# Headed attentions take in their norms, their weights are fetched a stage earlier, and GpSimd does every second tile of those norms

## The diff under test

- Both headed attentions normalise and turn their tokens inside their own stage, in groups of four tiles: VectorE takes the even tiles, GpSimd the odd ones. TensorE mixes the turning with keys, values and queries, and starts the scores of tiles 0 and 1 before all queries are done.
- The statistics that the layer 1 attention needs are made by VectorE in the quantised feed-forward's tile loop, with the inverse deviation on GpSimd. In the headed attention's tile loop VectorE also takes the output's statistics, which the feed-forward part after it uses (in layer 3 nothing uses them).
- Layer 1's attention weights are fetched in the quantised feed-forward, and the weights of the feed-forward and of the self attention's projections in the headed attention, on the queue that brings its bias tiles.
- ScalarE copies the values out of PSUM and GpSimd masks them and adds their bias; the stage of `bo` goes, and GpSimd adds it in the attention's stage.
- An expert layer issues the reading back of `x` in four parts and doesn't wait; the norm after it waits part by part.
- ScalarE runs a one-element function at the start of two stages.

```diff
             for t in range(NT):
+                if arrivals is not None and t % 4 == 0:
+                    dve.wait_ge(arrivals[t // 4], 16 * core.reloads)
                 dve.bn_stats(stats[:, t, :], src[:, t, :]).then_inc(stats_done, 1)
             for t in range(NT):
...
+        @block.sync
+        def _(sp):
+            fetch(sp)
...
+            pool.wait_ge(half_set, 1)
+            for t in range(NT):
+                pool.wait_ge(out_moments, t + 1)
+                pool.tensor_scalar(core.rstd[:, t:t + 1], core.moments[:, t, 1:2], EPS, None, ALU.add).then_inc(eps_done, 1)
+                pool.wait_ge(eps_done, t + 1)
+                pool.tensor_tensor(core.rstd[:, t:t + 1], core.rstd[:, t:t + 1], core.half[:], ALU.pow)
         @block.vector
         def _(dve):
@@ -554,6 +571,10 @@
                     round_hidden(t + 4)
                 dve.wait_ge(y_mm, t + 1)
                 dve.scalar_tensor_tensor(x[:, t, :], ps[:, 4 + t % 4, 0:D], hs[:, 3:4], x[:, t, :], ALU.mult, ALU.add).then_inc(y_sb, 1)
+                dve.wait_ge(y_sb, t + 1)
+                dve.bn_stats(core.stats[:, t, :], x[:, t, :]).then_inc(out_stats, 1)
+                dve.wait_ge(out_stats, t + 1)
+                dve.bn_aggr(core.moments[:, t, :], core.stats[:, t, :]).then_inc(out_moments, 1)
         @block.tensor
...
+    def fetch(self, sp):
+        fetch = self.loads.fetch
+        fetch(sp, "wk", self.wkT.rearrange("(k p) d -> p k d", p=P))
+        fetch(sp, "wv", self.wvT.rearrange("(k p) d -> p k d", p=P))
...
+        fetch(sp, "wq", self.wqT.rearrange("(k p) d -> p k d", p=P))
...
+        fetch(sp, "wo", self.woT.rearrange("(k p) d -> p k d", p=P))
...
         @block.sync
         def _(sp):
-            w.wait(sp)
             if bias is not None:
                 for t in range(NT):
+                    if t == 3:
+                        fetch(sp)
                     if t >= 3:
                         sp.wait_ge(s_sb, t - 2)
                     sp.dma_start(bt[:, t % 3, :, :], bias[t]).then_inc(bias_in[t % 3], 16)
@@ -671,6 +729,43 @@
                 pool.tensor_copy(ctx_main[:, k], by_batch[:, k, :, 0:MAIN].unsqueeze(2).broadcast_to([P, BATCH, 2, MAIN])).then_inc(ctx_done, 1)
                 pool.tensor_copy(ctx_rest[:, k], by_batch[:, k, :, MAIN:KEYS].unsqueeze(2).broadcast_to([P, BATCH, 8, REST])).then_inc(ctx_done, 1)
             pool.memset(v_main[:], 0.0).then_inc(zeros_done, 1)
+            pool.wait_ge(zeros_done, 1)
+            def normed_tokens(g):
+                for t in (4 * g + 1, 4 * g + 3):
+                    pool.tensor_scalar(xn[:, t, :], x[:, t, :], moments[:, t, 0:1], rstd[:, t:t + 1], ALU.subtract, ALU.mult).then_inc(normed_odd, 1)
+            if arrivals is not None:
+                for g in range(NCH):
+                    own = slice(4 * g, 4 * g + 4)
+                    pool.wait_ge(moments_done, 4 * g + 4)
+                    pool.tensor_scalar(rstd[:, own], moments[:, own, 1], EPS, None, ALU.add).then_inc(eps_done, 1)
+                    pool.wait_ge(eps_done, g + 1)
+                    pool.tensor_tensor(rstd[:, own], rstd[:, own], half[:].broadcast_to([P, 4]), ALU.pow).then_inc(rstd_done, 1)
+                pool.wait_ge(rstd_done, NCH)
+            for g in range(NCH):
+                normed_tokens(g)
+            pool.wait_ge(normed_odd, NT // 2)
+            w.wait(pool)
+            for b in range(BATCH):
+                pool.wait_ge(v_raw, 3 * b + 3)
+                if b:
+                    pool.wait_ge(v_sb, 3 if projection_bias else 1)
+                if projection_bias:
+                    for h in range(2):
+                        rows = slice(h * MAIN, (h + 1) * MAIN)
+                        own = v_main[rows, b, :, h, :]
+                        pool.tensor_tensor(own, own, bv_bc[rows].rearrange("p (j h d) -> p j h d", h=2, d=DK)[:, :, h, :], ALU.add).then_inc(v_sb, 1)
+                        pool.wait_ge(v_sb, 3 * b + h + 1)
+                    own = v_rest[:, b].rearrange("p g h d -> p (g h d)")
+                    pool.tensor_tensor(own, own, bv_bc[0:8 * REST], ALU.add).then_inc(v_summed, 1)
+                    pool.wait_ge(v_summed, b + 1)
+                own = v_rest[:, b]
+                pool.tensor_tensor(own, own, rest_of[:].unsqueeze(1).unsqueeze(3).broadcast_to([8 * REST, 2, 8, DK]), ALU.mult).then_inc(v_sb, 1)
+            if projection_bias:
+                pool.wait_ge(normed, NT // 2)
+                pool.wait_ge(v_sb, 3 * BATCH)
+                pool.tensor_tensor(out[:], out[:], w["bo"][:].unsqueeze(1).broadcast_to([P, NT, D]), ALU.add).then_inc(biased, 1)
             def below_maximum(t):
                 pool.wait_ge(max_done, t + 1)
...
+            def limits():
+                if bias is None:
+                    link(dve.tensor_scalar(bt[:], mt[:], -3e38, 3e38, ALU.mult, ALU.add))
+                    link(dve.scalar_tensor_tensor(bt[:], mt[:], NEG, bt[:], ALU.mult, ALU.add))
+            def normed_tokens(g):
+                if arrivals is not None:
+                    dve.wait_ge(rstd_done, g + 1)
+                for t in (4 * g, 4 * g + 2):
+                    dve.tensor_scalar(xn[:, t, :], x[:, t, :], moments[:, t, 0:1], rstd[:, t:t + 1], ALU.subtract, ALU.mult).then_inc(normed, 1)
+            def tokens_turned(g):
+                dve.wait_ge(xT_mm, 2 * g + 2)
+                dve.tensor_copy(xnT[:, 1, g * CH:(g + 1) * CH], ps[:, 5, :]).then_inc(xT_dve, 1)
+            def statistics(g):
+                for t in range(4 * g, 4 * g + 4):
+                    if t % 4 == 0:
+                        dve.wait_ge(arrivals[g], 16 * core.reloads)
+                    dve.bn_stats(stats[:, t, :], x[:, t, :]).then_inc(stats_done, 1)
+                for t in range(4 * g, 4 * g + 4):
+                    dve.wait_ge(stats_done, t + 1)
+                    dve.bn_aggr(moments[:, t, :], stats[:, t, :]).then_inc(moments_done, 1)
             def scores(t):
...
+            def output_statistics(t):
+                dve.wait_ge(y_sb, t + 1)
+                dve.bn_stats(stats[:, t, :], out[:, t, :]).then_inc(out_stats, 1)
+            def output_moments(t):
+                dve.wait_ge(out_stats, t + 1)
+                dve.bn_aggr(moments[:, t, :], stats[:, t, :])
+            if arrivals is not None:
+                for g in range(NCH):
+                    statistics(g)
+            normed_tokens(0)
+            normed_tokens(1)
+            tokens_turned(0)
+            normed_tokens(2)
+            block_keys()
+            tokens_turned(1)
+            limits()
+            normed_tokens(3)
+            tokens_turned(2)
             scores(0)
             maxima(0)
+            tokens_turned(3)
             scores(1)
             maxima(1)
+            if projection_bias:
+                dve.wait_ge(biased, 1)
+            dve.wait_ge(normed, NT // 2)
+            dve.wait_ge(normed_odd, NT // 2)
             for t in range(NT):
                 if t + 2 < NT:
                     scores(t + 2)
@@ -791,22 +912,54 @@
                     normalise(t - 1)
                 if t + 2 < NT:
                     maxima(t + 2)
+                if t >= 2:
+                    output_statistics(t - 2)
                 reciprocals(t)
+                if t >= 2:
+                    output_moments(t - 2)
                 if t:
                     add_projection(t - 1)
             normalise(NT - 1)
+            output_statistics(NT - 2)
+            output_moments(NT - 2)
             add_projection(NT - 1)
+            output_statistics(NT - 1)
+            output_moments(NT - 1)
         @block.scalar
         def _(act):
+            def tokens_turned(g):
+                act.wait_ge(xT_mm, 2 * g + 1)
+                act.copy(xnT[:, 0, g * CH:(g + 1) * CH], ps[:, 4, :]).then_inc(xT_act, 1)
+            def queries(c):
+                for k in range(KD):
+                    act.wait_ge(q_mm, KD * c + k + 1)
+                    out_, in_ = qT[:, k, c * CH:(c + 1) * CH], ps[:, 6 + k, :]
+                    if projection_bias:
+                        act.activation(out_, in_, ACT.Identity, bias=bqT[:, k:k + 1]).then_inc(q_sb, 1)
+                    else:
+                        act.copy(out_, in_).then_inc(q_sb, 1)
+            def values(b):
+                act.wait_ge(kv_mm, 2 + b)
+                act.wait_ge(zeros_done, 1)
+                for h in range(2):
+                    rows = slice(h * MAIN, (h + 1) * MAIN)
+                    act.copy(v_main[rows, b, :, h, :], ps[rows, 2 + b, 0:D].rearrange("p (j h d) -> p j h d", h=2, d=DK)[:, :, h, :]).then_inc(v_raw, 1)
+                act.copy(v_rest[:, b].rearrange("p g h d -> p (g h d)"), ps[0:8 * REST, 2 + b, D:2 * D]).then_inc(v_raw, 1)
+            act.activation(warm[:], half[:], ACT.Exp)
+            tokens_turned(0)
             w.wait(act)
-            for n in range(KD * NCH):
-                act.wait_ge(q_mm, n + 1)
```

(183 more changed lines are left out.)

147 lines of the change are left out of this document (76 added, 71 removed).

## What the kernel has to compute

```python
x = x + L0_xattn(norm(x), ctx)         # softmax over the queries
x = x + L0_ffn(norm(x))                # quantised weights and activations
x = x + L1_xattn(norm(x), ctx, bias)   # below
x = x + L1_ffn(norm(x))                # norm, self attention, norm, 8 experts (top 2)
x = x + L2_xattn(norm(x), ctx, mask)   # one head
x = x + L2_ffn(norm(x))                # 8 experts, threshold
x = x + L3_xattn(norm(x), ctx, mask)   # below
x = x + L3_ffn(norm(x))                # 8 experts, top 1

def L1_xattn(x_q, x_kv, bias):
    q, k, v = split(x_q @ Wq.T), split(x_kv @ Wk.T), split(x_kv @ Wv.T)   # 16 heads
    p = softmax(q @ k.T / sqrt(16) + bias)       # bias [2, 16, 1024, 77]
    x = x_q + merge(p @ v) @ Wo.T
    x = x + gelu((norm(x) * g1 + be1) @ W1.T + b1) @ W2.T + b2   # 256 -> 1024 -> 256
    return norm(x) * g2 + be2

def L3_xattn(q, k, v, mask):
    Q, K, V = split(q @ wq + bq), split(k @ wk + bk), split(v @ wv + bv)
    return merge(softmax(where(mask, -1e9, Q @ K.T / sqrt(16))) @ V) @ wo + bo
```

## Baseline

| | value |
|---|---|
| time, median of 3 runs | 2422.97 us (2415.36 to 2423.18) |
| the profiled execution | 2419.87 us, span 2418.1 us |
| mean granted TensorE clock | 0.904 of full speed |
| busy PE / VectorE / ScalarE / GpSimd | 82% / 46% / 37% / 28% |

### Its profile

One profiled execution on the slowest core, in us unless ns is written; L12 is line 12 of the kernel. 1 busy time (PEld: TensorE's weight loads), 2 busy tenths in 40 slices (PEclk: granted clock), 3 DMA queues, 4 the chain that ended last, 5 costly groups with the idle time before them and its releaser, 6 DMA issues. The chain is left out here.

```text
span 2418.1 us, 39195 instructions
## 1 busy us (share of the span) xinstructions
PE 1988.0 (82%) x12377; PEld 1455.3 (60%) x12378; DVE 1102.4 (46%) x2487; ACT 898.6 (37%) x1899; POOL 680.7 (28%) x679
## 2 busy tenths in 40 slices
PE   6797959855999999528999854799999997497698
PEld 5475636522233232327999843799999997365697
DVE  6855733535777775343223256322222221476221
ACT  2403622133777777202333310233333332163122
POOL 0102943301000000043444302344443432084243
PEclk9798979986999999858999965899999999698899
DMA  4002310023111110281222119122222221204621
GB/s 147 1 1 91 96 57 1 7 79 95 34 51 35 51 35 18 85 283 27 34 35 34 26 51 348 26 36 35 32 35 36 35 33 23 61 1 167 206 34 25
DMA packets 125316, 151.55 MB, mean 63 GB/s; under 512 B 27468, under 2 KB 105648, under 8 KB 125088
## 3 DMA queue, kind: packets, MB, share of 16 engines
q1 hardware_dynamic: 78351, 103.71, 13.4%
q0 software_dynamic: 24288, 31.81, 8.3%
q10 hardware_dynamic: 22578, 14.76, 2.1%
HBM read 114.63 MB, written 37.36 MB: 63 GB/s over the span
## 5 line engine op out<-in xcount | busy, mean ns | idle before, releaser
L1514 PE MATMUL banks<-m_rowsT,x_normT 128*128 128x128 f32 x4032 | 480.6, 278 | 12.4 <-issue 7.8
L1514 PEld LDWEIGHTS banks<-m_rowsT,x_normT 128*128 128x128 f32 x4032 | 470.1, 195 | 29.5 <-issue 11.6
L1523 PE MATMUL banks<-m_w,m_hT 128*128 x2016 | 462.3, 383 | 7.3 <-ACT m_hT L1781 5.6
L1523 PEld LDWEIGHTS banks<-m_w,m_hT 128*128 128x128 f32 x2016 | 375.3, 191 | 57.7 <-issue 8.5
L1791 ACT ACTIVATE m_y<-banks,m_weight 128x256 f32<-128x256 f32 x126 | 59.8, 475 | 637.7 <-PE banks L1526 532.3
L2195 ACT ACTIVATE sh_pT<-banks 128x1024 f32<-128x1024 f32 x256 | 250.8, 1023 | 26.6 <-PE banks L2154 26.5
L1781 ACT ACTIVATE m_hT<-banks,m_bias 128x128 f32<-128x128 f32 x848 | 230.3, 387 | 79.9 <-PE banks L1514 75.5
L2219 DVE TENSOR_REDUCE sh_mhalf<-banks 128x1 f32<-128x512 f32 x308 | 194.3, 684 | 35.3 <-PE banks L2103 35.3
L1449 POOL DMA_INDIRECT scratch_acc<-m_y,m_row_ids x106 | 168.2, 1587 | 118.6 <-ACT m_y L1791 75.4
L1709 DVE TENSOR_SCALAR m_bias<-m_b 128x8 f32 x108 | 22.0, 204 | 390.5 <-ACT m_hT L1781 390.5
L1706 DVE TENSOR_SCALAR x_normT<-m_w 128x2048 f32 x129 | 158.4, 1228 | 75.7 <-issue 71.9
(11 more groups left out here) (359 smaller groups left out, 2697.6 us busy)
## 6 DMA issues: line engine op xcount, KB each, us to landing
m_w<-L_W SPq DMA_DIRECT2D x32, 1024.0 KB, 16.0
m_w<-L1f_W SPq DMA_DIRECT2D x16, 1024.0 KB, 13.6
a_bt<-bias SPq DMA_DIRECT2D x16, 616.0 KB, 3.8
scratch_parts<-sp_part SPq DMA_DIRECT2D x48, 128.0 KB, 1.9
sh_ks<-scratch_parts SPq DMA_DIRECT2D x96, 64.0 KB, 2.3
scratch_rows<-x_norm ACTq DMA_DIRECT2D x3, 2048.0 KB
sh_qs<-scratch_parts SPq DMA_DIRECT2D x90, 64.0 KB, 2.4
scratch_acc<-x_resid ACTq DMA_DIRECT2D x2, 2048.0 KB, 17.8
```

The lines of the kernel that those rows point to most:

```text
L1514: mm = pe.matmul(ps[:, H_BANK[u] + f // 4, f % 4 * P:(f % 4 + 1) * P], w1_tile[:, u, k, f * P:(f + 1) * P], rowsT[:, u, k, :], start=(k == ...
L1523: mm = pe.matmul(ps[:, Y_BANK[u], 0:D], hT[:, u, f, :], w2_sb[:, bass.ds(e, 1), f, :], start=(f == 0), stop=(f == FB - 1 and b2 is None))
```

## A guess before measuring

The prediction took the kernel, where the change acts, as bound by latency at the joints between stages, with little TensorE work in them; 23.5 + 11 + 20 + 4 - 3.5 = 55 us saved gave 2368 us, range 2350 to 2386.

## Measured

Change in run time: -2.7%.

The kernel took 2352.91 us (median of 4 runs, 2350.58 to 2364.53) against 2423.07 us before: a ratio of 0.9727, 95% interval 0.9689 to 0.9765. The span of the profiled execution fell from 2418.1 to 2348.8 us, by 69.3; the mean granted clock rose from 0.904 to 0.915.

What follows compares the result with a forecast made beforehand.

Steps and rivals of the forecast that it cites:

- Feed-forward entry after the first headed attention: Entry of layer 1's feed-forward: with weights and statistics ready only about 1.5 us of inverse deviation remains; 23.5 us saved.
- Layer 1 attention up to its first tile: From the norm's beginning to the first tile's transposes in layer 1: about 32 us in place of 43.2, 11 saved.
- TensorE's turning of the tokens and its products: Layer 1 attention before its first tile: 6.1 us of turning and 20.4 us of products stay and set the pace.
- Layer 3, from the reading back of `x` to the first tile: Reload and way to layer 3's first tile, 63.3 us before: 15 us plus 28 us of TensorE work remain, 20 saved.
- 15 us to the last inverse deviation: Layer 3 joint: 15 us to the end of statistics and inverse deviations, with the parts of x arriving.
- 28 us of TensorE work: Layer 3 joint, after the inverse deviations: 28 us of TensorE work, partly at a low clock.
- The output bias: Layer 3's way to the first tile: counted only as a bias stage within the 54.5 us before, with no own size.
- Copying the context and normalising GpSimd's first two tiles: Layer 1 attention's start: about 5 us in which GpSimd copies the context and normalises its first odd tiles, before TensorE's work.
- The one-head attention's norm in layer 2: Norm of layer 2's one-head attention: it starts on the first part of x and saves about 4 us.
- Statistics in the tile loops: Tile loops: about 0.45 us more VectorE work a tile, mostly hidden in its 1.30 us idling; 1 us cost in all.
- Fetching ahead of bias tile 3: Headed attention's loads: prefetches issued ahead of bias tile 3 may cost 1 to 2 us.
- The quantised part's tail: End of the quantised feed-forward: a cost of 1 us.

## Review

### Why the prediction was right

The forecast was 2368 us in a range of 2350 to 2386, and the kernel took 2352.9 in place of 2423.1.

**The main cause is shorter joints between stages (a joint is the time from the last useful instruction of one stage to the first full tile of the next): 55.6 us of the 69.3 us by which the span fell lie in stretches that the change rewrote, nearly all at four joints.** The forecast had 55. By joint:

- Feed-forward entry after the first headed attention: forecast 23.5 us, measured 22.6 (25.84 to 3.24). With the feed-forward's weights fetched late again, at its own stage, the joint was 15.57 us, so 12.3 of the 22.6 us are the loads and 10.3 the statistics and the inverse deviation.
- Layer 1 attention up to its first tile: forecast 11, measured 11.4 (43.17 to 31.79). That TensorE's turning of the tokens and its products would set the pace is borne out: from its first turn to the first tile TensorE was busy for 26.05 of 26.73 us. That rests on the order. With all turns made first, then keys, values and all queries, and only then scores, the first tile came after 43.01 us, as before the change, with TensorE busy for 30.81 of 37.96 us. So the gain is the mixing of turns and queries with the first tiles' chain of scores, maxima and exponentials. The forecast named TensorE's work and not this.
- Layer 3, from the reading back of `x` to the first tile: forecast 20, measured 19.5 (63.27 to 43.79), 4.6 of it ahead of the norm. With all turns made first the part behind the norm's start took 47.93 us in place of 39.56, so 8.4 us is the mixing. The forecast's 15 us to the last inverse deviation were 12.1; GpSimd's first two tiles, not counted there, added 2.7. Its 28 us of TensorE work were 29.0. The output bias, which the forecast had only as a stage that goes, is still on the path: GpSimd adds it in 8.86 us, the first tile's subtraction comes 2.7 us late for that, and TensorE waits 1.73 us.
- Copying the context and normalising GpSimd's first two tiles was counted as 5 us before the first turn, and was that: 5.06 us. GpSimd takes 1.22 us for a tile, where VectorE needs 0.41. With VectorE doing all tiles the first turn came at 1.69 us and layer 1's first tile 2.6 us sooner (layer 3's 0.8), though the whole kernel, at 2349.89 us, can't be told from the change. So this part of the change works against it. The Trainium skill (GPSIMD Engine Reference, 4.1 Engine selection) sends elementwise work to VectorE, which agrees; it also calls one-input work on GpSimd roughly line-rate, and here the measurement decides: 1.22 us a tile is three times VectorE's.

Where terms were off:

- The one-head attention's norm in layer 2 was to begin on the first part of `x` and save 4 us; it saved 1.9. The stage behind the reading back began 6.67 us after the first issue, and VectorE then took all sixteen tiles' statistics in 5.33 us without waiting for a part. What ended the stage wasn't the transfer but GpSimd's drain, the instruction with which it ends its part of a stage. The others were let go at 1368.6, right behind it.
- Statistics in the tile loops were to cost 1 us. Layer 1's loop took 83.80 us against 86.24 and layer 3's 87.14 against 86.57: together 1.9 us shorter. A steady tile still takes 5.31 us with VectorE waiting 0.92 us for TensorE, where it waited 1.30; what was won lies in the first tiles.
- Fetching ahead of bias tile 3 was to cost 1 to 2 us. It cost nothing: the loop took 83.77 us without it. The quantised part's tail cost 1.7 in place of 1.

GpSimd's drain at the end of the expert layer of layer 1, kernel before and kernel after (columns: count, duration in ns least/median/most, start):

```profile
L1283 POOLq DRAIN  x1: 6352/6352/6352, 1392.4 to 1392.4; - x1
```

```profile
L1476 POOLq DRAIN  x1: 6352/6352/6352, 1362.1 to 1362.1; - x1
```

Before, these 6.35 us lay hidden behind the wait for the transfer, and the joint was 8.58 us; without the wait the drain sets it. Ahead of layer 3 the drain took 3.91 us, and the joint fell to 4.23. Both lengths are the same within 0.01 us in all eight traces; why the two differ isn't shown.

That the rows of the joints and loops came to 55.6 us against a forecast of 55 is in part luck: the joints gave 3.1 us less than forecast, and the loops, fetches and tail, counted as a cost of 3.5 us, gave 0.2 back.

The sum missed one thing, which made the time 15 us shorter than forecast and left it only 3 us inside the range: it let the rest of the program stand still. The stretches outside the joints and loops fell by 13.7 us together, 17.7 in layer 2 alone. There 32 products took 7.1 us in place of 13.9, and the granted clock in that attention rose from 0.69 to 0.93, the rest of the layer adding to it. The same code can have either clock: with a pause of 5.5 us put ahead of layer 2's norm in the changed kernel the products took 13.9 us again, and the stretch behind it was 13.1 us longer. How long TensorE idled ahead of that attention doesn't decide it alone: 21.41 us before the change and 25.00 with the pause went with 13.9 us, 19.50 after the change with 7.1, but 21.84, when `x` was waited for again, with 7.95. What places the low clock in a given run stays open. In eight traces of eight kernels, that stretch of the same code took 631.7 to 649.5 us, and the kernel before was the longest. With the changed attentions and no pause it took at most 636.4 us, with the old ones at least 640.8, so that the change has a part in it isn't ruled out. The kernel before by itself also varies: in twenty further runs it took from 2409.98 us (granted clock 0.908) to 2429.54 us (0.898), with medians of 2417.26 and 2419.67 in place of 2423.07. Part of the 70 us may therefore be no lasting gain of the change: the interval of the ratio reaches from 57 to 75 us.

### What to carry to other kernels

When a program is a chain of stages, measure each joint from the last useful instruction of one to the first full tile of the next. Such a joint can be summed from the trace to within a microsecond or two, if the engine that will pace it is named. Merging stages pays by what it lets run side by side, so order the instructions for the first tile's chain and not by the steps of the algorithm; give work to GpSimd only where nobody waits for it. Where a wait is taken away, look at what it had hidden: here it was GpSimd's drain. Count separately what the same code does in both traces. A gain or loss there can be the clock alone, which here also differed between runs of one kernel.

### What the runs showed of the hardware

- The same 32 products took 13.9 us in two kernels, 7.1 in two and 7.7 to 7.9 in four, with no change in their code. The clock granted in the attention around them went between 0.68 (with the pause) and 0.93; over the products alone it was 0.50 (1.2 GHz) where they took 13.9 us and 1.00 (2.4 GHz) where they took 7.1. The Trainium skill (TensorE: Matmul & The Clock Gate, What's actually happening) says that the number of slow matmuls with which a kernel starts differs between runs of one kernel, and puts the cost of that start below 1% of a typical span. No kernel was traced twice here, and the low clock told of here lay in mid-kernel. The timed runs do show that one kernel differs from run to run: twenty runs of the kernel before spread over 19.6 us, 0.8% of their time, the longest with the lowest granted clock (0.898). That is more than several parts of this change were worth.
- GpSimd's drain at the end of an expert layer took 6.35 us in layer 1 and 3.91 in layer 2; where nobody waited for the transfer, every engine's next stage began right behind it.
- GpSimd normalised a 128x256 fp32 tile with a scalar per partition in 1.22 us (VectorE: 0.41), and raised 128x4 values to a power in 1.05 us.
- Reading 2 MB of `x` back and waiting took 8.6 to 8.8 us with one transfer, 9.0 to 9.3 with four; without the wait the next stage began after 4.23 us in one place and 6.67 in another, each 0.3 us behind the end of GpSimd's drain of 3.91 and 6.35 us.
